# First attention of a graph network: the ring of gathered rows goes from ten slots to twelve

### What is the reference?

```python
def gat_conv(x, W, attn_l, attn_r, src, dst, n_nodes):
    H, D = attn_l.shape                       # 8 heads of 64
    feat = (x @ W).reshape(n_nodes, H, D)
    el = jnp.einsum('nhd,hd->nh', feat, attn_l)
    er = jnp.einsum('nhd,hd->nh', feat, attn_r)
    e = jax.nn.leaky_relu(el[src] + er[dst], NEG_SLOPE)
    m = jax.ops.segment_max(e, dst, num_segments=n_nodes)
    ex = jnp.exp(e - m[dst])
    denom = jax.ops.segment_sum(ex, dst, num_segments=n_nodes)
    alpha = ex / denom[dst]
    out = jax.ops.segment_sum(alpha[:, :, None] * feat[src], dst, num_segments=n_nodes)
    return out.reshape(n_nodes, H * D)
...
x = gat_conv(h, W1, attn_l1, attn_r1, src, dst, n)    # first attention
x = jax.nn.elu(x)
out = gat_conv(x, W2, attn_l2, attn_r2, src, dst, n)
```

### Which lines change?

The ring has twelve pairs: the two new ones are the first 2080 floats of `a4`, which is all of it. The four rows of `ctm`, 8 partitions by 129, move to what is free of `yt`, `a3` and `wts`. The load of `msmall` into `a4` waits for all slots' matmuls.

```diff
-NR = 10
+NR = 12
...
         hpair = [a3[:, 2 * W1 * i:2 * W1 * (i + 1)] for i in range(6)] + [wts[:, 2 * W1 * i:2 * W1 * (i + 1)] for i in range(4)]
+        hpair += [a4[:, 2 * W1 * i:2 * W1 * (i + 1)] for i in range(2)]
         hrows = [t[:, W1 * k:W1 * (k + 1)] for t in hpair for k in range(2)]
...
-        ctm = a4[0:8, 0:4 * (P + 1)].rearrange("p (k n) -> p k n", k=4)
+
+        yt_flat = yt[:, :, :].rearrange("p u n -> p (u n)")
+        ctm = [t[0:8, o:o + P + 1] for t, o in ((yt_flat, GW // 4), (yt_flat, GW // 4 + P + 1), (a3, 12 * W1), (wts, 8 * W1))]
...
-                    to = ctm[:, 2 * u + w, 0:P] if w else ctm[:, 2 * u, 1:P + 1]
-                    init = -BIG if u == w else ctm[:, 2, 0:1] if u else ctm[:, 1, P:P + 1]
+                    to = ctm[2 * u + w][:, 0:P] if w else ctm[2 * u][:, 1:P + 1]
+                    init = -BIG if u == w else ctm[2][:, 0:1] if u else ctm[1][:, P:P + 1]
...
             for u in range(4):
                 e.wait_ge(st_out[u], 16 * len(range(u, NB, 4)))
+            e.wait_ge(head_mm, NS)
             e.dma_start(msmall, mt_d[NHEX - 1, :, :]).then_inc(msmall_in, 16)
```

More of the change, by code:

```diff
@@ L867, in er_sweeps @@
                     e.wait_ge(st_out[u], 16 * len(range(u, NB, 4)))
-                e.memset(ctm[:, 0, 0:1], -BIG).then_inc(*V.inc())
-                e.memset(ctm[:, 3, P:P + 1], -BIG).then_inc(*V.inc())
+                e.memset(ctm[0][:, 0:1], -BIG).then_inc(*V.inc())
+                e.memset(ctm[3][:, P:P + 1], -BIG).then_inc(*V.inc())
                 e.wait_ge(hl_in, 32)
@@ L886, in er_sweeps @@
                 e.wait_ge(*V.last())
-                e.tensor_copy(ctm[:, 1, P:P + 1], bmax[:, :]).then_inc(*V.inc())
-                e.tensor_copy(ctm[:, 2, 0:1], bmax[:, :]).then_inc(*V.inc("border max"))
+                e.tensor_copy(ctm[1][:, P:P + 1], bmax[:, :]).then_inc(*V.inc())
+                e.tensor_copy(ctm[2][:, 0:1], bmax[:, :]).then_inc(*V.inc("border max"))
                 MARK["er ct"] = SLOT[0]
@@ L1634, in carry_in @@
                 for w in range(2):
-                    c = ctm[:, 2 * u + w, 1:P + 1] if w else ctm[:, 2 * u, 0:P]
+                    c = ctm[2 * u + w][:, 1:P + 1] if w else ctm[2 * u][:, 0:P]
                     t = e.transpose(mp[0][:, 256 + 8 * w:264 + 8 * w], c, ident[0:8, 0:8])
```

### What does the profiler show before the change?

How to read it: one execution, slowest core, us unless ns; L and a number is a source line. 1 busy time by engine, 2 the same in 40 slices (tenths; PEclk the granted TensorE clock), 3 DMA queues, 4 the chain that set the end, 5 groups by cost and what they waited for, 6 DMA issues and landing times.

```text
span 2995.9 us, 51446 instructions
## 1 busy us (share of the span) xinstructions
PE 2577.8 (86%) x18059; PEld 1927.5 (64%) x18059; DVE 2344.0 (78%) x3121; ACT 1279.5 (43%) x3089; POOL 1013.2 (34%) x1235
## 2 busy tenths in 40 slices
PE   5777777899989999889599999787777777978999
PEld 2666666444535555579588888665555555767888
DVE  7999999689533444488899999997777777787776
ACT  7888888011000111200155555465555554404443
POOL 3000000011210222303177777677777775004000
PEclk8999999999989999999799999999999999969999
DMA  5444444643438777334288888678778786163453
GB/s 146 177 177 177 177 177 177 210 134 122 144 125 274 255 253 256 115 105 129 66 234 229 233 227 230 182 222 216 217 217 217 217 217 193 30 188 111 150 160 102
DMA packets 311101, 538.20 MB, mean 180 GB/s; under 512 B 108482, under 2 KB 213460, under 8 KB 310596
## 3 DMA queue, kind: packets, MB, share of 16 engines
q1 hardware_dynamic: 241700, 309.63, 31.6%
q0 software_dynamic: 69152, 225.28, 26.5%
HBM read 420.89 MB, written 115.11 MB: 179 GB/s over the span
## 4 chain that ended last, share of the span: by engine, by line
PE 63%; DVE 25%; issue 4%; ACT 4%; DMA 2%; POOL 1%; DVEq 0%; SPq 0%; ACTq 0%; POOLq 0%
PE ps L1705 26%; PE ps L1487 15%; PE ps L1693 9%; DVE a L584 9%; PE ps L1622 6%; DVE a L579 4%; DVE a L580 3%; PE ps L1393 2%; PE ps L1620 2%; DVE a L820 1%; PE ps L1513 1%; DVE a L619 1%; DVE a L852 1%; DMA a<-ot_d 1%; ACT oht L1358 1%
## 5 line engine op out<-in xcount | busy, mean ns | idle before, releaser
L1814 POOL DMA_INDIRECT a<-t,mid x502 | 484.6, 965 | 280.7 <-issue 144.3
L1487 PE MATMUL ps<-a 128*128 128x512 f32 x1200 | 555.4, 602 | 13.4 <-DVE a L761 13.4
L1705 PE MATMUL ps<-a,oh 128*128 128x260 f32 x2008 | 486.9, 390 | 81.2 <-issue 49.2
L1358 ACT ACTIVATE oht<-iota,mid 128x128 f32<-128x128 f32 x830 | 333.3, 402 | 441.3 <-PE ps L1705 400.4
L1705 PEld LDWEIGHTS ps<-a,oh 128*128 128x128 f32 x2008 | 365.9, 190 | 182.8 <-issue 85.8
L1454 PE MATMUL ps<-a 128*128 128x200 bf16 x1568 | 320.5, 255 | 108.5 <-issue 52.0
L1705 PE MATMUL ps<-wts,oh 128*128 128x260 f32 x1312 | 319.4, 391 | 58.8 <-ACT oh L1360 30.8
L1487 PEld LDWEIGHTS ps<-a 128*128 128x128 f32 x1200 | 218.9, 192 | 221.8 <-issue 215.3
L1166 DVE TENSOR_TENSOR a<-a,ps 128x1040 f32<-128x1040 f32 x251 | 309.2, 1233 | 59.2 <-DMA a<-t,mid 56.9
L1814 POOL DMA_INDIRECT wts<-t,mid x328 | 311.9, 951 | 108.9 <-issue 94.2
L1764 POOL TENSOR_SCALAR rstd<-mv 128x1 f32<-128x1 f32 x75 | 30.3, 404 | 916.0 <-DVE mv L471 913.8
(11 more groups left out here) (327 smaller groups left out, 3920.4 us busy)
## 6 DMA issues: line engine op xcount, KB each, us to landing
a<-at_d SPq DMA_DIRECT2D x60, 1280.0 KB, 6.1
at_d<-a SPq DMA_DIRECT2D x49, 800.0 KB, 3.3
mt_d<-a SPq DMA_DIRECT2D x49, 800.0 KB, 4.9
a<-mt_d SPq DMA_DIRECT2D x30, 1280.0 KB, 6.1
a<-trlo_d SPq DMA_DIRECT2D x49, 512.0 KB
ot_d<-a SPq DMA_DIRECT2D x49, 320.0 KB, 5.7
a<-ot_d SPq DMA_DIRECT2D x49, 256.0 KB, 3.3
a<-t,mid POOLq DMA_INDIRECT x502
```

What stands on the lines that cost most here:

```text
L1358: e.activation(oht[:, k, :], iota[:, :], ACT.Abs, bias=ndl[:, k, s:s + 1]).then_inc(*own.inc())
L1487: m = e.matmul(acc[f].rearrange("p (x d) -> p x d", x=8), X[:, hi, P * f:P * (f + 1)], a, start=(hi == 0), stop=end, skip_group_check=True)
L1705: t = e.matmul(pbig[b][:, 512 * u:512 * u + 260], oh[:, so, k, :], hrows[2 * r + k][:, 260 * u:260 * (u + 1)], start=(k == 0), stop=(k == 1))
L1814: e.indirect_dma_start(out=hrows[2 * r + k], out_offset=None, in_=t2, in_offset=bass.IndirectOffsetOnAxis(ap=srci[:, k, s:s + 1], axis=0)) ...
```

### What were the times without the change?

| what | value |
|---|---|
| median of 3 runs | 2996.5 us (2994.86 to 2999.92) |
| profiled execution, its own time | 2997.89 us |
| its span | 2995.9 us |
| slots: first and last multiply of a pair (L1166) start at | 1482.4 and 2532.2 us |
| busy over the span: PE, DVE, ACT, POOL | 86%, 78%, 43%, 34% |
| VectorE idle before L1166, ended by a gather's landing | 59.2 us (pairs in a3) and 36.8 us (pairs in wts) |
| GpSimd idle before L1814, ended by L1705's matmuls | 77.5 us in 47 waits |

### What was expected?

It took TensorE and VectorE to bound the slots until about 2000 us, then GpSimd's gathers. Two slots less at 2.48 us gave 5.0 us off, all else nothing: 2991.5 us, range 2987.5 to 2996.

### Faster or slower?

Run time stayed within half a per cent, down by 0.24%.

| | before | after |
|---|---|---|
| median of 12 runs each | 2997.84 us | 2990.48 us |
| ratio, 95% interval | | 0.9976 [0.9968, 0.9984] |
| profiled execution: its time, its span | 2997.89, 2995.9 us | 2988.17, 2986.2 us |
| first to last multiply of a pair starts | 1482.4 to 2532.2: 1049.8 us | 1481.9 to 2524.6: 1042.7 us |
| last gather starts | 2526.3 us | 2520.2 us |

The kernel is 0.24% faster, 7.2 us of 2997.84 by the ratio (4.8 to 9.6 us by its interval; the medians differ by 7.4). The two traces differ by more, 9.7 us of span: 7.1 us lie between the first and the last multiply of a slot's rows, 0.5 us ahead of it and 2.1 us behind it. In the changed kernel the gather is line L1817, the multiply L1169, the slot's matmuls L1708.

A forecast was written before the change was run, and what follows sets the result against it.

The forecast's parts named there:

- the second part: Slots after about 2000 us: GpSimd's gathers set the pace, 2.48 us a slot; TensorE needs 1.98 and VectorE 1.88 us.
- the first part: Slots until about 2000 us, with lookups and sweeps beside them: TensorE and VectorE bind, so nothing is gained.
- The term of 5.0 us for two slots: GpSimd enters the stretch after about 2000 us two slots further ahead: 2 x 2.48 = 5.0 us less.
- waits for matmuls between 1800 and 2000 us: GpSimd's waits at a full ring, 18.8 us in 19 waits: the time of the two slots was to come from these.
- the gathers added at the start: Two further gathers at the start of the slots, said to fall before GpSimd's long wait for VectorE.
- the small load: Load that now waits for the last matmul: needed only in the second attention; no time counted for it.
- The way to the other side: Longer gather queue slows each gather or its landing: 20 ns on each of 830, 16.6 us, so about 3008 us; slower 0.05.
- a difference within 0.2%: Whole kernel: gain of 0.17%, just short of the 0.2% bound; chances within 0.2% 0.59, faster 0.36, slower 0.05.

### Why was the prediction right, and where its sum was short?

The main cause of the 7.2 us is the lead, that is, how many slots GpSimd's gathers are ahead of the matmuls. From about 1960 us on, GpSimd issues gathers with hardly a wait for a free pair (1.8 us in all before the change), one each 1.25 us, 2.5 us a slot, while TensorE and VectorE could do a slot in about 2.0 us. Two pairs more in the ring bring it there two slots further ahead. With the twelve pairs kept but GpSimd held to ten slots ahead, the kernel took 3001.05 us; with twelve slots ahead 2996.03 us: 5.0 us, which is 2 x 2.48. (These and the other trial kernels below have one thing more than the changed kernel: two waits of the first stage take the larger of a loaded number and 1. This cost some microseconds, so trial kernels are compared with each other.)

Point by point:

- That GpSimd sets the pace in the second part, and that only the lead on entering it counts: right. With a lead of ten up to slot 169 and twelve from slot 170 on, the kernel took 2995.43 us, as with twelve throughout (2996.03 us); with twelve up to slot 169 and ten behind it 2999.97 us, as with ten throughout (3001.05 us). In the first part nothing is gained: a lead of twelve there that goes back to ten at slot 170 ends in longer waits at a full ring, 66.4 us in place of 61.0 us from 1480 to 1900 us. The consumers do use up the longer lead long before the end: VectorE waits for landings from about 2014 us on, and from about 2002 us on before the change.
- The term of 5.0 us for two slots: right, by 5.0 us between the kernels held to ten and with twelve slots ahead throughout, and 4.5 us between the two that change at slot 170. By the means of these four kernels' 44 executions it is 4.6 us, 3.5 to 5.7 us with 95%. The last gather, counted from the first multiply, starts at 1038.7 us with twelve slots ahead in the second part and at 1043.3 and 1043.7 us with ten. In the changed kernel it is 1038.3 us, and 1043.9 us before, 5.6 us. Some 0.6 us of that go with the gather's own time, 946 ns by the median in the one trace and 947 in the other. They are no effect of the twelve pairs: with ten slots ahead it is 1043.0 to 1043.3 us in the three traces with 946 ns, and 1043.7 and 1043.9 us in the two with 947.
- That the two slots come out of waits for matmuls between 1800 and 2000 us: wrong as put. Those waits are 18.8 us before and 18.5 us after. The changed kernel fetches the two slots much earlier, in four further gathers from 1382.9 to 1387.9 us, and takes the time from the wait for VectorE behind them, 46.9 us in place of 51.9; it then carries the lead through the first part. (The prediction did say that the gathers added at the start fall before GpSimd's long wait for VectorE, but counted two for four, and did not see that this is where the lead comes from.) It comes to the same sum, as the run shows that gains the lead only after slot 169: there the waits from 1900 to 1965 us do fall, from 15.6 to 11.1 us.
- That the small load, since it is needed only later, costs nothing in its new place: true, but the step stopped there and missed what leaves its old place. Before, its 800 KB went out at 2515 us among the last gathers; the DMA engines were 90% busy from 2515 to 2520 us in place of 76%, and VectorE waited 1.40 us for a landing ahead of the last multiply but one, where nothing makes up for it. The last multiply started 5.9 us after the last gather, in the changed kernel 4.4 us. With the later load alone in the kernel before (and the two changed waits of the first stage) the trace has 4.4 us and no such wait, where the same kernel without the later load has 5.9 us and a wait of 1.29 us. So the term is 1.5 us in the slots' stretch, and the sum with it 6.5 us. That these 1.5 us reach the end of the kernel is not shown: the two took 3001.66 and 3001.81 us, which is no difference and excludes none of 1.5 us, and the kernel with twelve pairs, the later load and ten slots ahead took 1.0009 of the kernel before, no less than the 1.0006 of the kernel before with the changed waits alone. By the Trainium skill, DMA: Bandwidth & Descriptors, Issuing engines are not separate DMA queues, transfers of SyncE and of GpSimd run on the same 16 engines and interleave; the traces agree, with the 90% and the 1.5 us.
- The rest, 7.2 less 5.0 and 1.5, is 0.7 us and smaller than the 2.4 us to either side that the times leave open. The 7.1 us of the traces' slots are 5.0, 0.6 and 1.5. The 2.1 us by which the changed kernel's trace is shorter behind the last multiply (461.6 and 463.7 us) have no cause shown. With the two changed waits of the first stage in the kernel before and in the changed kernel alike, the whole change was worth 4.2 us (some 0.4 to 8), which fits the 5.0 us of the lead and leaves open how much more there is.
- The way to the other side, a longer queue that makes each gather or its landing slower by 20 ns, for 16.6 us: did not happen. A gather takes 946 ns on GpSimd after the change and 947 before it, and the distance from one to the next is 1.25 us in both. Its price was too high as well: it counted all 830 gathers, though by the prediction's own account only those of the second part set the pace. These are some 450 from 1960 us on, so 20 ns would be 9 us, as an estimate.
- The time, 2991.5 us, is 1.0 us from the 2990.48 us measured, and that closeness is in part luck: the gain was 2.4 us larger than the 5.0 us forecast by the medians, and the kernel before came out 1.3 us slower, at 2997.84 us over 12 runs and not at the 2996.5 us of three. The forecast called a difference within 0.2% the likeliest; the measured one is 0.24%, just beyond that bound, with an interval of 0.16 to 0.32% that lies on both sides of it. With the 1.5 us of the load the sum of 6.5 us, 0.22%, would have been beyond it as well.

### What carries over to other kernels?

When an engine waits at a full ring for a time and then sets the pace without waiting, a deeper ring is worth the added slots times that engine's pace, once, whatever the sum of its waits: here 2 x 2.5 us, with 77.5 us of waits before the change and 76.3 us after. It matters only that the lead is there when the pace changes, not where it was gained, and that the consumers can use it up before the end. And look at what a moved transfer leaves behind as well as at where it goes: here a load of 800 KB among the last gathers cost 1.5 us at the end of the slots, though it was needed only in the second attention.

### What did the runs show of the hardware?

- One indirect gather of 128 rows of 2080 bytes holds GpSimd for 946 ns by the median, and the next starts 1.25 us after it, all the way from 1960 us to the last gather; the first seven gathers of the slots, from 1354 to 1366 us, took 1.0 to 2.1 us each. The 1.25 us are 213 GB/s (128 x 2080 bytes in 1.25 us), close to the 217 GB/s of all transfers in that stretch, and the DMA engines are busy to 0.78 with it: the issue on GpSimd, and not the DMA engines, sets the pace. Where the 800 KB load ran beside the gathers and the DMA engines were busy to 0.90, from 2515 to 2520 us before the change, the gathers still started 1.25 us apart. From issue to landing a gather takes 3.7 us by the median. As an estimate from the Trainium skill, DMA: Bandwidth & Descriptors, Anatomy of one DMA (about 2.0 us and bytes over 436 GB/s), it would be 2.6 us; the trace has more, and the measurement decides.
- All six trial kernels have two waits of the first stage that take the larger of a loaded number and 1, one register operation more each time. The first stage ends at the same time with and without that (ScalarE's last clearing of a window starts at 529.0 us in the changed kernel and at 529.3 us with them). Yet the traces are longer later on: 461.6 and 463.7 us from the last multiply to the end without them, 466.3 to 468.1 us in the six kernels with them, and in some of them the slots start later too (1482.0 to 1487.8 us, against 1481.9 and 1482.4). The third 50 us behind the last multiply, in the lookups of the second attention, are here for the kernel before and then for the same with the two waits:

```profile
2632.20:2682.20 50.00, 39.48 (x1432) 38.36 (x1429) 43.14 (x79) 0.00 (x0) 0.00 (x0) 0.64 0.78 238
```

```profile
2635.90:2685.90 50.00, 35.30 (x1303) 34.69 (x1303) 39.26 (x72) 0.00 (x0) 0.00 (x0) 0.66 0.71 224
```

TensorE gets 1303 matmuls done in place of 1432, at about the same granted clock (0.66 and 0.64). In the same stretch the changed kernel has 1461, and the other five kernels with the two waits 1328 to 1374. Why a register operation more some 2100 us earlier should do that was not tried and stays open. All six kernels have it, so it does not explain the differences between them; its size isn't constant, though, and the whole times of the kernel with and without the later load could hide a microsecond in it.
